# B, C, dt and the mean projected with 49 columns as weights, and turned by a second matmul

## The edit

`w_kind` holds 49 columns (B and C, the transformed dt, the mean) and zeros up to 64, and is now the weight; `xc` is streamed, 128 columns. Even tiles go to the first 64 rows of the result, odd ones to the other 64. ScalarE copies the result to `by_kind`, ahead of the two squares in `tokens_out`, and one more matmul (`raw_sums`, behind x's transposes at step 3) adds the halves, turns them to tokens and repeats the columns, with `spread` made of the identity. The selection moves from step 16 to step 17, and on ScalarE `decays` moves behind `rows_out`. `w_all` now lies in a gate buffer and serves the preparation only.

```diff
--- before.py
+++ after.py
@@ -94,7 +94,9 @@
 
         w_in_s = sb("w_in_s", [P, KC, 2 * DI])
         w_out_s = sb("w_out_s", [P, NT, DM])
-        w_all = sb("w_all", [P, NT, KIND + 1])
+
+        w_kind = sb("w_kind", [P, NT, 64])
+        spread = sb("spread", [P, KIND + 1])
         w_rows = sb("w_rows", [P, 2, KIND])
         w_dt_s = sb("w_dt_s", [NS, 32])
         vec_s = sb("vec_s", [P, NT, V_ALL])
@@ -119,6 +121,7 @@
         taps = [sb(f"taps{q}", [P, 4, TAPS, B, HIST + T]) for q in range(2)]
         cv = sb("cv", [P, 512])
         xc = sb("xc", [P, NT, TOK])
+        by_kind = sb("by_kind", [P, TOK])
         raw = sb("raw", [P, KIND + 1])
         square = sb("square", [P, 2])
         eps = sb("eps", [P, 1])
@@ -167,6 +170,7 @@
 
 
         w_proj = gate[0][:, 0:6, :].rearrange("p a b -> p (a b)").rearrange("p (j s k) -> p j s k", j=NT, k=3)
+        w_all = gate[1][:, 0:5, :].rearrange("p a b -> p (a b)").rearrange("p (j k) -> p j k", j=NT)
         w_dtx_s = d_xn[1][0:NS, :, :]
         w_shift = d_xn[0][:, 0:5, :].rearrange("p a b -> p (a b)").rearrange("p (j k) -> p j k", j=NT)
 
@@ -179,6 +183,7 @@
         a_full, a_free, b_full, b_free, o_full = (sem(n) for n in ("a_full", "a_free", "b_full", "b_free", "o_full"))
         xt_ready, silu_done = (sem(n) for n in ("xt_ready", "silu_done"))
         taps_free, conv_step, conv_done = ([sem(f"{n}{q}") for q in range(2)] for n in ("taps_free", "conv_step", "conv_done"))
+        kind_full, kind_out, spread_ready, kinds_set = (sem(n) for n in ("kind_full", "kind_out", "spread_ready", "kinds_set"))
         raw_full, raw_out, tok_out, square_done, var_step, var_ready, std_ready, rstd_ready, shift_ready, bcd_step, bcd_ready = (
             sem(n) for n in ("raw_full", "raw_out", "tok_out", "square_done", "var_step", "var_ready", "std_ready", "rstd_ready", "shift_ready",
                              "bcd_step", "bcd_ready"))
@@ -509,13 +514,23 @@
 
                 if at(k, -2):
                     pe.wait_ge(w_rows_ready, 1)
+                    pe.wait_ge(kinds_set, 4)
                 elif has(k, 1, NCH):
                     pe.wait_ge(y_turned, k * 2 - 1)
                 else:
                     pe.wait_ge(raw_out, k + 2)
                 for jh in range(NT):
-                    mm = pe.matmul(o_ps[:, 0:KIND + 1], xc[:, jh, :], w_all[:, jh, :], start=(jh == 0), stop=(jh == NT - 1))
-                mm.then_inc(raw_full, 1)
+                    col = 64 * (jh % 2)
+                    mm = pe.matmul(o_ps[col:col + 64, P:P + TOK], w_kind[:, jh, :], xc[:, jh, :],
+                                   start=(jh < 2), stop=(jh >= NT - 2), tile_position=(0, col))
+                mm.then_inc(kind_full, 1)
+
+            def raw_sums(k):
+
+                if at(k, -2):
+                    pe.wait_ge(spread_ready, 5)
+                pe.wait_ge(kind_out, k + 3)
+                pe.matmul(o_ps[:, 0:KIND + 1], by_kind[:, :], spread[:, :], start=True, stop=True).then_inc(raw_full, 1)
 
             def to_tokens(k, h):
 
@@ -602,6 +617,7 @@
                 to_tokens(-2, 0)
                 to_tokens(-2, 1)
                 raw_stats(-2)
+                raw_sums(-2)
                 pe.wait_ge(xt_ready, 2)
                 pe.wait_ge(rows_ready, 4)
                 project_in(xb[0], early_full[0], x_t[1], 0)
@@ -614,6 +630,7 @@
                 to_tokens(-1, 0)
                 to_tokens(-1, 1)
                 raw_stats(-1)
+                raw_sums(-1)
                 x_transpose(-1)
                 open_b(-1, B_XR0)
                 pe.wait_ge(xt_ready, 3)
@@ -671,6 +688,8 @@
                         raw_stats(k)
                     if t == 3 and front1:
                         x_transpose(k)
+                    if t == 3 and front2a:
+                        raw_sums(k)
                     if t == 4 and back:
                         y_turn(k - 1, 1)
                     if t in XR0_AT and front1:
@@ -681,7 +700,7 @@
                         in_quad(b_bank, b_full, x_t[k3], 0, 0, s)
                     if t == 11 and front2b:
                         to_channels(k, np_, 0)
-                    if t == 16 and front2b:
+                    if t == 17 and front2b:
                         select(k, np_)
                     if t in XR1_AT and front1:
                         s = XR1_AT.index(t)
@@ -817,6 +836,8 @@
                     else:
                         act.wait_ge(a_full, job_a(k, A_TOK1) + 1)
                     act.activation(x_tok[kp][h][:, :], (b_bank, a_bank)[h][:, :], ACT.Copy).then_inc(tok_out, 1)
+                act.wait_ge(kind_full, k + 3)
+                act.activation(by_kind[:, :], o_ps[:, P:P + TOK], ACT.Copy).then_inc(kind_out, 1)
                 for h in range(2):
                     act.wait_ge(tok_out, k * 2 + (5 + h))
                     act.sem_inc((b_free, a_free)[h], 1)
@@ -974,9 +995,10 @@
                     x_norm(k)
                 if front2b:
                     times_d(k, np_, 0)
-                    decays(k, np_)
                 if scan:
                     rows_out(k, 0)
+                if front2b:
+                    decays(k, np_)
                 if front1:
                     taps_of(k, 1)
                 if front2b:
@@ -1005,7 +1027,9 @@
         def _(dve):
 
             dve.memset(eps[:, :], EPS)
-            dve.memset(w_all[:, :, KIND:KIND + 1], -1.0 / DI)
+            dve.memset(w_kind[:, :, 48:64], 0.0).then_inc(kinds_set, 1)
+            dve.wait_ge(kinds_set, 1)
+            dve.memset(w_kind[:, :, 48:49], -1.0 / DI).then_inc(kinds_set, 1)
             dve.memset(g[:, RING - 1, :], 0.0)
             dve.memset(ones_w[:, :], 1.0).then_inc(consts_set, 1)
             dve.wait_ge(vecs_loaded, VECS * DMA)
@@ -1126,6 +1150,12 @@
                                 last = dve.tensor_scalar(dst[:, jh, NS:KIND].rearrange("p (k s) -> p k s", k=2),
                                                          w_proj[:, jh, :, 1:3].rearrange("p s k -> p k s"), scale, None, ALU.mult)
                             last.then_inc(w_ready, 1)
+                        dve.wait_ge(w_ready, 1)
+                        dve.tensor_copy(w_kind[:, :, 0:2 * NS], w_all[:, :, 0:2 * NS]).then_inc(kinds_set, 1)
+                        dve.tensor_copy(w_kind[:, :, 2 * NS:3 * NS], w_all[:, :, 3 * NS:4 * NS]).then_inc(kinds_set, 1)
+                        for to, kind, wide in ((0, 0, 2 * NS), (2 * NS, NS, NS), (3 * NS, 2 * NS, NS), (4 * NS, 2 * NS, NS), (KIND, 3 * NS, 1)):
+                            dve.tensor_tensor(spread[:, to:to + wide], ident_s[:, kind:kind + wide],
+                                              ident_s[:, 64 + kind:64 + kind + wide], ALU.add).then_inc(spread_ready, 1)
                         dve.wait_ge(bias_ready, 1)
                         conv(dve, w, 0, 1)
                         dve.wait_ge(w_rows_full, 1)
```

## The computation

```python
# x: (4, 1024, 512); d_inner = 1024, d_state = 16; all f32
xr, gate = jnp.split(x @ W_in.T, 2, axis=-1)
xr = xr + t_emb[:, None, :]
xc = silu(causal_depthwise_conv4(xr, W_conv) + b_conv)
mu, var = xc.mean(-1), xc.var(-1)
xn = (xc - mu) / sqrt(var + 1e-5) * ln_g + ln_b
Bm, Cm, dt = jnp.split(xn @ W_xproj.T, 3, axis=-1)          # 16 columns each
dt = jnp.tanh(dt @ W_dt.T + b_dt) * 0.01
Ad = 1.0 + dt * -jnp.tanh(A_log)
Bd = Bm * jnp.minimum(norm(xn), 1.0)
h  = clip(h * ad[:, :, None] + bd[:, :, None] * xt[:, None, :], -10, 10)   # 1024 steps
yt = einsum('bd,bdh->bh', ct, h)
out = x + ((ys + D * xn) * silu(gate)) @ W_out.T
```

## The kernel as it stood

| what | before |
|---|---|
| time, median of 3 runs | 1486.13 us |
| the profiled execution's own time | 1482.81 us |
| its span in the trace | 1481.0 us |
| mean granted TensorE clock | 0.976 of full speed |
| busy: TensorE matmul / weight load | 95% / 58% |
| busy: VectorE / ScalarE / GpSimd | 91% / 65% / 67% |

### One profiled run, no edit

How to read it: one execution, slowest core, us unless ns; L and a number is a source line. 1 busy time by engine, 2 the same in 40 slices (tenths; PEclk the granted TensorE clock), 3 DMA queues, 4 the chain that set the end, 5 groups by cost and what they waited for, 6 DMA issues and landing times.

```text
span 1481.0 us, 30340 instructions
## 1 busy us (share of the span) xinstructions
PE 1406.7 (95%) x9696; PEld 859.2 (58%) x9696; DVE 1342.2 (91%) x2508; ACT 967.2 (65%) x2439; POOL 998.9 (67%) x955
## 2 busy tenths in 40 slices
PE   6589999999999999999999999999999999998884
PEld 6565656556566556656655566665556666554331
DVE  5699999999999999999999999999999999999993
ACT  5776676776667677666767766677776667775100
POOL 2246777777777877777787777777777777775212
PEclk8899999999999999999999999999999999999986
DMA  6333222333332233333323333332333332223300
GB/s 209 66 61 65 58 64 63 75 71 69 80 68 64 62 72 75 67 79 70 65 63 68 80 64 77 73 65 62 65 77 72 72 77 65 62 56 73 71 18 21
DMA packets 155783, 103.08 MB, mean 70 GB/s; under 512 B 74736, under 2 KB 142576, under 8 KB 155520
## 3 DMA queue, kind: packets, MB, share of 16 engines
q1 hardware_dynamic: 155648, 101.34, 31.7%
HBM read 23.71 MB, written 8.39 MB: 22 GB/s over the span
## 4 chain that ended last, share of the span: by engine, by line
PE 85%; DVE 10%; ACT 2%; issue 2%; POOL 1%; DMA 0%; POOLq 0%; SPq 0%; DVEq 0%; ACTq 0%
PE b_bank L444 23%; PE y_ps L480 15%; PE o_ps L503 15%; PE xb L465 12%; PE a_bank L444 8%; DVE w L1167 5%; PE o_ps L517 4%; DVE g L1172 3%; PE o_ps L496 2%; PE a_bank L549 2%; PE b_bank L528 1%; PE a_bank L457 1%; PE a_bank L528 1%; ACT taps L776 1%; PE o_ps L579 0%
## 5 line engine op out<-in xcount | busy, mean ns | idle before, releaser
L1167 DVE SCALAR_TENSOR_TENSOR w<-g,par,xb 128x512 f32<-128x512 f32 x1024 | 765.3, 747 | 55.5 <-PE xb L465 15.9
L1172 DVE TENSOR_SCALAR g<-w 128x512 f32<-128x512 f32 x1024 | 499.0, 487 | 25.8
L444 PEld LDWEIGHTS b_bank<-x_t,w_in_s 128*128 128x128 f32 x2944 | 348.9, 191 | 88.1 <-issue 85.7
L444 PE MATMUL b_bank<-x_t,w_in_s 128*128 128x128 f32 x2944 | 385.9, 281 | 1.7 <-ACT taps L776 0.9
L776 ACT ACTIVATE taps<-b_bank,vec_s 128x128 f32<-128x128 f32 x960 | 254.9, 418 | 59.5 <-PE b_bank L444 59.4
L480 PE MATMUL y_ps<-g,cw 128*32 128x512 f32 x2048 | 276.3, 612 | 4.1 <-DVE g L1172 3.9
L503 PE MATMUL o_ps<-w_out_s,yg 128*128 128x512 f32 x512 | 273.6, 629 | 3.4 <-POOL yg L1212 3.4
L465 PE MATMUL xb<-xs,uw 64*128 64x512 bf16 x1024 | 224.8, 436 | 19.0 <-DVE w L1167 18.8
L465 PEld LDWEIGHTS xb<-xs,uw 64*128 64x128 bf16 x1024 | 73.2, 140 | 177.8 <-issue 80.7
L1203 POOL TENSOR_TENSOR y_sum<-y_sum,d_xn 128x512 f32<-128x512 f32 x64 | 94.5, 1477 | 114.9 <-DVE w L1167 90.9
L444 PEld LDWEIGHTS a_bank<-x_t,w_in_s 128*128 128x128 f32 x1024 | 126.4, 195 | 53.0 <-issue 50.3
(11 more groups left out here) (114 smaller groups left out, 1542.8 us busy)
## 6 DMA issues: line engine op xcount, KB each, us to landing
xs<-parts SPq DMA_DIRECT2D x512, 128.0 KB
x_in<-x_d SPq DMA_DIRECT2D x32, 256.0 KB
uw<-u_turned SPq DMA_DIRECT2D x512, 4.0 KB
x_res<-x_d SPq DMA_DIRECT2D x32, 256.0 KB
out_d<-o_sb SPq DMA_DIRECT2D x32, 256.0 KB
w_in_s<-w_in_d SPq DMA_DIRECT2D x4, 512.0 KB, 7.0
w_in_s<-w_in_d SPq DMA_DIRECT2D x1, 2048.0 KB, 16.7
w_out_s<-w_out_d SPq DMA_DIRECT2D x1, 2048.0 KB, 21.2
```

The lines of the kernel that those rows point to most:

```text
L444: mm = pe.matmul(bank[:, TOK * s:TOK * s + TOK], w_in_s[:, c, col0 + chan(jh):col0 + chan(jh) + P], src[:, c, :], start=(c == 0), stop=(c ...
L1167: dve.scalar_tensor_tensor(out=w[:, :], in0=g[:, (t - 1) % RING, :], scalar=par[kp][:, 0, t:t + 1], in1=xb[t % XB][:, :], op0=ALU.mult, op ...
L1172: dve.tensor_scalar(g[:, t % RING, :], w[:, :], LIM, -LIM, ALU.min, ALU.max).then_inc(clipped, 1)
```

## Forecast, written ahead of the run

TensorE, never idle, was taken as the bound, with VectorE at most about 0.46 us per chunk behind. About 0.35 us saved in 30 chunks, -10.5 us, and +2 us for preparation gave 1477.5 us, range 1469 to 1491.

## Timing with the edit

New time over old: 1.0027, so close to no change.

The changed kernel takes 1490.25 us (median of 11 runs, 1488.76 to 1491.33) against 1485.92 us (11 runs, 1484.71 to 1487.13): a ratio of 1.0027, 95% interval 1.0018 to 1.0036. It is 4.3 us, or 0.3%, slower, and the interval leaves no doubt of the sign; 8.4 us less was forecast. The time lies just inside the range of 1469 to 1491.

A forecast was written before the change was run, and what follows sets the result against it.

The forecast's parts named there:

- slow side: Column groups do not overlap: projection near 2 us, sums over 1 us late at step 5, 1500 us; slower had chance 0.22.
- TensorE is never idle, VectorE has one wait per chunk, and this caps the gain: VectorE waits for a broadcast ahead of step 20; TensorE work is worth at most about 0.46 us per chunk.
- The new passes take 1.06 us, the turning sum 0.25: TensorE's new projection: 16 passes in two side-by-side column groups take 1.06 us, the turning sum's matmul 0.25.
- The move of the selection and of the decays (ScalarE's block behind it) I hold to be neutral: Moving the selection on TensorE and the decays on ScalarE was claimed to cost or gain nothing.
- TensorE saves about 0.7 us: Per chunk, ahead of the late broadcast: 2.01 us of old projection go, 1.06 and 0.25 come; VectorE becomes the bound.
- The variance (VectorE's, at step 5) comes 0.45 us late, and most of that vanishes since TensorE runs ahead: ScalarE's new copy delays the step 5 variance by 0.45 us; TensorE and ScalarE running ahead removes most of the stall.
- +2 us for the preparation: The longer preparation was claimed to add 2 us to the kernel's time.

## Afterwards

### Why the prediction was wrong

The forecast was 1477.5 us; the kernel takes 1490.25, where it took 1485.92 before. That lies within the range only by luck: its slow side was reckoned for two column groups that do not overlap, and they do overlap.

The main cause of the measured outcome is that the selection (16 small passes of TensorE), moved one step later, now splits a run of 16 passes of the input projection. TensorE still sets the time of a chunk of 32 steps and has more to do than before: in its chain of waits the stretch with the selection grew by 0.34 us, and the stretch with the projection on B, C and dt shrank by 0.26 only. The chunk grew from 43.02 to 43.10 us; with the selection put back alone it is 42.82, and the kernel takes 1481.13 us.

- **"TensorE is never idle, VectorE has one wait per chunk, and this caps the gain": right, with a smaller cap.** The wait was put at 0.46 us; the step that holds it is 0.39 us longer than without it, in the mean of chunks 8 to 27 (1.64 against 1.25). With the new projection but the selection in its old place that wait went, and the chunk took 42.82 us.
- **"The new passes take 1.06 us, the turning sum 0.25": right.** The chain has 1.05 and 0.18. The Trainium skill, "TensorE: Matmul & The Clock Gate", section "Part 3: Packing small matmuls — row/col tiling", says that matmuls on different tiles of the array run at the same time; this trace agrees, with 1.05 us for 16 passes of 128 columns in two groups, where 16 full-width ones took 1.98.
- **"The move of the selection and of the decays (ScalarE's block behind it) I hold to be neutral": this step failed, and it alone turns the sign.** Made alone on the kernel before, the move cost 7 us (1493.07 against 1486.25) and 0.33 us per chunk; taken out of the changed kernel alone, it left 1481.13 us, 9 less. The selection used to stand behind a contraction, where the chain gave it 0.12 us, and ahead of 16 passes in one piece, 1.98 us. Between two pieces of the input projection it takes 0.26, and the pieces 1.09 each. The prediction gave no price for what the selection splits, and no reason for holding it neutral.
- **"TensorE saves about 0.7 us": mis-sized, 0.26.** The passes were priced rightly, and what comes behind them was left at nothing. ScalarE frees the bank of x's transposes behind its new copy, and so behind the projection. They waited 0.23 us, and took 0.66 us where they took 0.44 right behind other passes. With the banks freed first, in the changed kernel, that stretch took 1.85 us, 0.53 less than before the change, and the time was 1481.57 us. So 0.17 of the 0.7 us do not come even then: the transposes took 0.59 us behind the two column groups, where they took 0.44 behind the old projection.
- **"The variance (VectorE's, at step 5) comes 0.45 us late, and most of that vanishes since TensorE runs ahead": half wrong.** The step became 0.22 us longer (1.53 us against 1.31), and in no kernel with ScalarE's new copy ahead of both squares did that vanish, not even in the one with the selection in its old place and the banks freed first, where TensorE had slack (1479.59 us, 42.82 per chunk). There the chain shows TensorE waiting for a bank that ScalarE frees at VectorE's pace, which bounds its lead; that is read from the chain, and no run was made on it. With the first square put into the gap in which ScalarE waited for the projection, and nothing else changed, the 0.22 us went and the kernel took 1473.03 us, at 42.59 us per chunk. The same edit made alone on the changed kernel took them away too, but the chunk fell by 0.14 us only (42.96 us; 1484.85 us in all), since TensorE was the bound there.
- **"+2 us for the preparation": not shown.** The scan begins at 86.84 us where it began at 84.68, but 1.4 us of these 2.2 come before any new instruction has a part in the chain: in the changed kernel's trace the first input projection waited for its weights to arrive, and ended at 16.26 us instead of 14.82. Among all traces the scan begins at 84.7 and 87.9 us with the old preparation and between 86.4 and 88.8 with the new one, so one trace of each cannot price it.
- **Left out: chunk 29, in which the last chunk's B, C and decays are made, 2.2 us of the trace.** There TensorE's granted clock was 0.51 of full from 1361 to 1368 us, that is the lower of its two levels, 1.2 instead of 2.4 GHz; before the change the same stretch ran at 1.00.

Timelines of TensorE in chunk 29: the same four passes of the output projection, first before the change:

```profile
1358.26 1.88 PE L503 MATMUL o_ps<-w_out_s,yg 128*128 128x512 f32 x4
```

and after it, at half the clock:

```profile
1363.46 1.12 PE L564 MATMUL a_bank<-order_s,x_tok 128*128 128x128 f32 x4 [1.20 <-ACTq L906]
1364.37 3.62 PE L508 MATMUL o_ps<-w_out_s,yg 128*128 128x512 f32 x4
```

What sets this off stays open. The clock fell at about 1361 us, at the end of a wait of 1.08 us for ScalarE, and TensorE had waited 0.97 us for VectorE shortly before; before the change it waited just as long at the same two places, and the clock stayed at full. An earlier wait, at 1347 us, did grow, from 0.97 us to 1.33. The wait of 1.20 us in the line above came when the clock was already low. With the selection's move alone, on the kernel before, that wait was longer still, 1.52 us, and the clock stayed at full (the transposes behind it took 0.66 us, not 1.12):

```profile
1369.88 0.66 PE L549 MATMUL a_bank<-order_s,x_tok 128*128 128x128 f32 x4 [1.52 <-ACTq L885]
```

So no single one of these waits decides it. The mean granted clock of chunk 29 was 1.00 in both traces with the old projection and 0.92 to 0.96 in all six with the new one, and the chunk took 41.8 us in the first two and from 41.8 to 44.6 in the six. In these eight traces the dip goes with the new projection and not with the selection's move; no run was made to test that. It does not turn the sign: the longest chunk 29, 44.58 us, stands in the kernel with the banks freed first, which took 1481.57 us. The Trainium skill, "TensorE: Matmul & The Clock Gate", section "What's actually happening", says that the clock's changes fall at another place from run to run of one kernel; the timed runs agree so far that their mean granted clock differs: of 12 runs of the kernel before, four had 0.971 and took 1486.6 to 1488.2 us, and eight had 0.975 or 0.976 and took 1483.9 to 1486.8. Where in the kernel it fell is known for the traced execution alone.

How the cost of the selection's move splits between the step and the order of the decays on ScalarE was not run apart; the chain puts all of it on TensorE's split.

### What to carry to other kernels

On an engine that is the bound, price a moved block by what it splits: read from the chain how long the pieces take in one run and how long when interrupted, since a block that nobody waits for can still cost its neighbours more than its own time: here the two pieces took 0.20 us more than the unbroken run, and the block itself 0.14 more than in its old place. When a new wait goes into an engine's program, look at everything that stands behind it, bank releases above all, and fill the wait with work that is ready. And where two engines are within one per cent of each other (here 42.6 and 43.0 us per chunk before the change), a gain on one is worth only the other's wait for it; the second bound must be moved as well.

### What the runs showed of the hardware

- Passes are cheaper in an unbroken run: eight passes of 128 x 128 took 1.09 us of the chain on each side of the 32-column selection, sixteen unbroken ones 1.98; four transposes took 0.44 us right behind the old projection, 0.59 behind the two column groups, and 0.66 behind those and a wait.
- Sixteen matmul passes on two column groups of 64, with 128 streamed columns, took 1.05 us; sixteen full-width ones took 1.94 with 81 streamed columns and 1.98 with 128.
- ScalarE's release of a bank, placed in its queue behind a copy and another release, reached TensorE 0.23 us after the projection's end, 0.07 us before the copy's own end (739.79 against 739.86); with one release less behind the copy it was 0.10.
- TensorE's granted clock fell to 0.51 for 7 us though none of its waits since 1344 us, 17 us before, had been longer than 1.33 us.
